# Softmax weights of two attention stages by (head parity, query) x (sequence, key), without zero blocks

## The diff under test

Scores and weights now stand as (head parity, query) by (head pair, sequence, key), 128 x 1024, and the block-diagonal tile with its zeros is gone. Eight transposes of 128 x 128 per tile replace sixteen; afterwards a tile's partitions are (sequence, key), and a value matmul contracts over one sequence's 64 partitions. In stage c the weights are not scaled: the output is multiplied by 1/sum when VectorE reads it from PSUM, and the masked copy of K has four blocks per 64 features instead of eight per 128. In stage d GpSimd scales all rows in place. One copy by ScalarE and one by VectorE bring stage c's transposes from PSUM (two and two before), two by ScalarE those of stage d (four before). Wo's rows are put into the new order of heads on the host. Some semaphores and PSUM banks are named anew.

```diff
 def c_scores(t):
     ...
     for k in range(KC):
         for b in range(2):
-            mm = pe.matmul(bank[2 + k][S * b:S * b + S, :], qkT[:, q, 0, k * P + S * b:k * P + S * b + S],
-                           kbd[:, k, b, :], start=True, stop=True)
+            for par in range(2):
+                for r in range(2):
+                    rows_ = slice(S * r, S * r + S)
+                    mm = pe.matmul(sc_c[S * par:S * par + S, r, k, :, b, :],
+                                   qkT[rows_, q, 0, k * P + S * b:k * P + S * b + S],
+                                   km[rows_, k, par::2, S * b:S * b + S], start=True, stop=True)
 def c_values(t):
     ...
-    for u in range(4):
-        after(pe, (s_cA, s_cD)[u % 2], 2 * t + u // 2 + 1)
-        for h in range(4 * u, 4 * u + 4):
-            mm = pe.matmul(bank[4][:, h * HDC:(h + 1) * HDC], aT[:, h * P:(h + 1) * P],
-                           vs_c[:, t % 4, h * HDC:(h + 1) * HDC], start=True, stop=True)
+    pe.wait_ge(c_cA, t + 1)
+    pe.wait_ge(c_cD, t + 1)
+    after(pe, c_cx, t)
+    after(pe, c_ctc, t)
+    after(pe, res, 2 * NT + t if t else 0)
+    for r in range(2):
+        for k in range(KC):
+            for j in range(2):
+                g = 4 * r + 2 * k + j
+                for par in range(2):
+                    h = 8 * k + 4 * r + 2 * j + par
+                    for b in range(2):
+                        keys = slice(S * b, S * b + S)
+                        mm = pe.matmul(bank[4 + b][S * par:S * par + S, g * HDC:(g + 1) * HDC],
+                                       aTc[keys, q, g * P + S * par:g * P + S * par + S],
+                                       vs_c[keys, t % 4, h * HDC:(h + 1) * HDC], start=True, stop=True)
 # stage c, TensorE, one step: 2 x 4 transposes in place of 4 x 4
-    turn_attn(t2, 2, [(res, 2 * NT + t3 + 1)])
-    turn_attn(t2, 3, [(s_cD, 2 * t2 + 1)])
     c_values(t2)
 # stage c, VectorE: scaling on the way out, at the head of a step
+def c_context(t):
+    dve.wait_ge(c_av, t + 1)
+    dve.wait_ge(c_rs, t + 1)
+    after(dve, c_ct, t)
+    nc.vector.tensor_tensor(cx ..., pv ..., rsum[:, t % 2, :] ..., ALU.mult).then_inc(c_cx, 1)
-def softmax_weights(m):
-    ...
-    nc.vector.tensor_tensor(v, e_v[0:S], over_keys(rsum, slice(0, S)), ALU.mult).then_inc(s_nv, 1)
 def d_scores(t):
-    for h in range(NH):
-        kv = NH + h // (NH // KV)
+    for n in range(NH // 2):
+        kv = NH + n // 2
         for b in range(2):
-            mm = pe.matmul(psc[S * b:S * b + S, h * S:(h + 1) * S], ...)
+            for par in range(2):
+                h = 2 * n + par
+                mm = pe.matmul(psc[S * par:S * par + S, n * P + S * b:n * P + S * b + S], ...)
 def d_values(t):
-    for kv in range(KV):
-        after(pe, (s_cA, s_cD)[kv % 2], 2 * m + kv // 2 + 1)
-        pe.matmul(attn_bank(m, kv), vs[:, m % 2, kv * HD:(kv + 1) * HD],
-                  aT[:, kv * 512:(kv + 1) * 512], start=True, stop=True).then_inc(d_av, 1)
+    pe.wait_ge(s_cA, 2 * t + 2)
+    for g in range(2):
+        for i in range(2):
+            kv = 2 * g + i
+            for b in range(2):
+                keys = slice(S * b, S * b + S)
+                mm = pe.matmul(d_bank(2 * g + b)[:, i * D:(i + 1) * D], vs[keys, t % 2, kv * HD:(kv + 1) * HD],
+                               aT[keys, kv * D:(kv + 1) * D], start=True, stop=True)
+                if i == 1:
+                    mm.then_inc(d_av, 1)
 def d_outs(t, last_values, heads):
-        if h % 4 == 0:
-            pe.wait_ge(d_oD, 4 * t + h // 4 + 1)
+        if h % 8 == 0:
+            pe.wait_ge(d_oD, 4 * t + h // 4 + 2)
 # stage d, GpSimd: all 128 rows, in place
-    v = bd[S:P, m % 2, :].rearrange("p (h k) -> p h k", h=NH)[:, :, S:P]
-    nc.gpsimd.tensor_tensor(v, e_v, r, ALU.mult).then_inc(s_ng, 1)
+    e = eb[:, t % 2, :].rearrange("p (h k) -> p h k", h=NH)
+    nc.gpsimd.tensor_tensor(e, e, r, ALU.mult).then_inc(s_nw, 1)
 # stage c, GpSimd: masked K, 2 instructions of 128 x 512 per tile in place of 4
-    for b in range(2):
-        nc.gpsimd.tensor_tensor(kbd[:, k, b, :] ..., ALU.mult).then_inc(c_kbd, 1)
+    nc.gpsimd.tensor_tensor(km[:, k, :, :] ..., ALU.mult).then_inc(c_km, 1)
```

More of the change, by code:

```diff
@@ L33 @@
 KC = D // P
-KBD_SHARED = 1
+KM_SHARED = 1
 E = 8
@@ L244, in build @@
             sem(n) for n in "b_lg b_log b_th b_gate b_h b_silu b_mul b_t b_tA b_tD b_y b_dif".split())
[L245 to L248, removed]
+        c_qk, c_qkc, c_v, c_vc, c_km, c_sc, c_av, c_cx, c_ct, c_ctc, c_wo = (
+            sem(n) for n in "c_qk c_qkc c_v c_vc c_km c_sc c_av c_cx c_ct c_ctc c_wo".split())
+        c_sub, c_exp, c_rs, c_t, c_cA, c_cD = (sem(n) for n in "c_sub c_exp c_rs c_t c_cA c_cD".split())
+        s_sub, s_exp, s_rs, s_nw, s_t, s_cA = (sem(n) for n in "s_sub s_exp s_rs s_nw s_t s_cA".split())
         d_z, d_ss, d_ms, d_rms, d_pj, d_rope, d_radd, d_vc, d_T, d_qc, d_sc, d_av, d_oA, d_oD, d_wo, d_xp = (
@@ L272, in at, with c_bank, d_bank, o_part @@
             return per * (j + LEAD) + g + 1
-        def attn_bank(m, u):
-            return bank[((7, 6, 5, 6) if m < NT else (4, 5, 7, 6))[u]]
+        def c_bank(u):
+            return bank[6 + u]
+        def d_bank(u):
+            return bank[(4, 5, 7, 6)[u]]
+        def o_part(i, u):
+            return oT[i].rearrange("x (n b k) -> x n b k", n=NH, b=2)[:, u // 2 * 8:u // 2 * 8 + 8, u % 2, :]
+        aTc = aT[:, :].rearrange("p (q n) -> p q n", q=2)
+        sc_c = psc[:, :].rearrange("x (r c j b k) -> x r c j b k", r=2, c=KC, j=2, b=2)
         def proj_bank(g):
@@ L470, in _, with c_turn_attn @@
                     b_turn(t1, 1)
[L473 to L477, removed]
+            def c_turn_attn(t, u):
+                pe.wait_ge(c_exp, t + 1)
+                after(pe, (c_cA, c_cD)[u], t)
                 for i in range(4):
-                    h = 4 * u + i
-                    mm = pe.transpose(attn_bank(m, u)[:, i * P:(i + 1) * P], bd[:, m % 2, h * P:(h + 1) * P], ident)
-                mm.then_inc(s_t, 1)
+                    g = 4 * u + i
+                    mm = pe.transpose(c_bank(u)[:, i * P:(i + 1) * P], eb[:, t % 2, g * P:(g + 1) * P], ident)
+                mm.then_inc(c_t, 1)
             def c_project(t):
@@ L523, in c_turn @@
                 pe.wait_ge(c_cx, t + 1)
[L524 to L527, removed]
+                for b in range(2):
+                    mm = pe.transpose(bank[4][:, D + b * P:D + (b + 1) * P], cx[:, b * P:(b + 1) * P], ident)
                 mm.then_inc(c_ct, 1)
@@ L583, in d_turn @@
                             (d_qc, 5 * t + 3))[g])
-                if g < 2:
-                    after(pe, (s_cD, s_cA)[g], 2 * (NT + t - 1))
+                if t == 0 and g < 2:
+                    pe.wait_ge((c_cA, c_cD)[g], NT)
                 for i in range(4):
@@ L589, in d_turn, with d_turn_attn @@
                 mm.then_inc(d_T, 1)
+            def d_turn_attn(t, u, guard):
+                pe.wait_ge(s_nw, t + 1)
+                for g in guard:
+                    after(pe, *g)
+                for i in range(4):
+                    n = 4 * u + i
+                    mm = pe.transpose(d_bank(u)[:, i * P:(i + 1) * P], eb[:, t % 2, n * P:(n + 1) * P], ident)
+                mm.then_inc(s_t, 1)
             def d_scores(t):
                 pe.wait_ge(d_qc, 5 * t + 5)
-                pe.wait_ge(s_sub, NT + t)
+                if t == 0:
+                    pe.wait_ge(c_sub, NT)
+                after(pe, s_sub, t)
                 pe.wait_ge(masked, 2)
@@ L598, in d_scores @@
                               half(ident_h), causal, start=True, stop=False)
-                for h in range(NH):
-                    kv = NH + h // (NH // KV)
+                for n in range(NH // 2):
+                    kv = NH + n // 2
                     for b in range(2):
[L602 to L605, removed]
+                        for par in range(2):
+                            h = 2 * n + par
+                            mm = pe.matmul(psc[S * par:S * par + S, n * P + S * b:n * P + S * b + S],
+                                           qT[:, h * P + S * b:h * P + S * b + S],
+                                           qT[:, kv * P + S * b:kv * P + S * b + S],
+                                           start=False, stop=(n % 4 == 3 and b == 1))
                 mm.then_inc(d_sc, 1)
             def d_values(t):
-                m = NT + t
                 pe.wait_ge(d_vc, t + 1)
-                for kv in range(KV):
-                    after(pe, (s_cA, s_cD)[kv % 2], 2 * m + kv // 2 + 1)
-                    pe.matmul(attn_bank(m, kv), vs[:, m % 2, kv * HD:(kv + 1) * HD],
-                              aT[:, kv * 512:(kv + 1) * 512], start=True, stop=True).then_inc(d_av, 1)
+                pe.wait_ge(s_cA, 2 * t + 2)
+                for g in range(2):
+                    for i in range(2):
+                        kv = 2 * g + i
+                        for b in range(2):
```

(102 more changed lines are left out.)

92 lines of the change are left out of this document (33 added, 59 removed).

## The program it belongs to

```
x = x + sigmoid_attention(layernorm(x), ctx)               # stage a
x = x + moe_ffn(layernorm(x))          # 8 experts, top 2, hidden 176     (stage b)
x = x + cross_attention(layernorm(x), ctx)                 # stage c
x = x + layer_ffn(layernorm(x))                            # stages d, e, f

cross_attention:  Q, K, V = q Wq+bq, kv Wk+bk, kv Wv+bv    # 16 heads of 16
                  softmax(Q K^T / 4) V, joined, Wo + bo    # each sequence by itself, 64 x 64 per head
layer_ffn:        h = rmsnorm(x);  q (16 heads of 128), k, v (4 heads of 128) = h wq, h wk, h wv
                  rope on q and k;  causal softmax(q k^T / sqrt(128)) v, joined, wo, + residual
                  rmsnorm, router over 8 experts, top 2, hidden 896 (silu(h w1) * h w3) w2, + residual
```

## Where the time went without the edit

| | before |
|---|---|
| measured, median of 3 runs | 768.93 us (766.37 to 771.11) |
| span of the profiled execution | 770.7 us |
| PE (TensorE matmul) busy | 683.6 us, 89% |
| PEld (weight load) busy | 529.4 us, 69% |
| DVE (VectorE) busy | 386.0 us, 50% |
| ACT (ScalarE) busy | 235.0 us, 30% |
| POOL (GpSimd) busy | 209.3 us, 27% |
| chain that ended last, by engine | PE 62%, DVE 14%, issue 8%, POOL 7%, DMA 6%, ACT 2% |

### One profiled run, no edit

The page is one execution under the profiler, slowest core; times in us unless marked ns, Lnnn a source line. Parts: engine busy times, 40 slices in busy tenths (PEclk is TensorE's granted clock), DMA queues, the critical chain, the costliest instruction groups (busy, mean ns, idle before and its releaser), DMA issues.

```text
span 770.7 us, 12556 instructions
## 1 busy us (share of the span) xinstructions
PE 683.6 (89%) x4030; PEld 529.4 (69%) x4031; DVE 386.0 (50%) x856; ACT 235.0 (30%) x480; POOL 209.3 (27%) x259
## 2 busy tenths in 40 slices
PE   6799999967999988899998998878499999999991
PEld 4499999945777676687776776766266666666661
DVE  4765465437577556765696786753411111111114
ACT  2632232214334224235324324333122222222220
POOL 2101010026546423533544534522101111011110
PEclk9989999988789777999999999997599999999996
DMA  8499000060000000000000000212203333344105
GB/s 336 167 238 199 2 1 1 1 271 3 0 1 1 1 1 1 1 1 1 1 15 16 0 15 15 93 66 92 107 28 109 141 142 148 155 170 162 35 21 171
DMA packets 21169, 56.43 MB, mean 73 GB/s; under 512 B 3104, under 2 KB 16032, under 8 KB 19456
## 3 DMA queue, kind: packets, MB, share of 16 engines
q1 hardware_dynamic: 19440, 51.19, 20.1%
q0 software_dynamic: 1680, 4.60, 1.6%
HBM read 77.49 MB, written 14.07 MB: 119 GB/s over the span
## 4 chain that ended last, share of the span: by engine, by line
PE 62%; DVE 14%; issue 8%; POOL 7%; DMA 6%; ACT 2%; SPq 0%; DVEq 0%; POOLq 0%; ACTq 0%
PE p L367 9%; PE p L709 7%; PE psc L709 7%; PE p L725 6%; POOL R L1535 6%; PE p L518 4%; DMA WM<-in_w_f_dram 4%; PE psc L367 4%; PE p L480 3%; PE p L624 2%; PE psc L507 2%; PE psc L602 2%; PE p L613 2%; DVE mx L1161 2%; PE p L492 1%
## 5 line engine op out<-in xcount | busy, mean ns | idle before, releaser
L1400 DVE TENSOR_TENSOR R<-R,psc 128x448 f32<-128x448 f32 x40 | 24.9, 621 | 125.3 <-PE psc L709 122.1
L367 PE MATMUL p<-WM_halves,xT_halves 128*128 128x352 f32 (+1 forms) x224 | 73.9, 378 | 0.0
L709 PE MATMUL p<-WM,R 128*128 (+1 forms) x160 | 69.0, 554 | 2.6 <-DMA WM<-in_w_f_dram 2.1
L709 PE MATMUL psc<-WM,R 128*128 (+1 forms) x160 | 67.9, 548 | 0.0
L1476 POOL TENSOR_TENSOR bd<-e_sb,rsum 64x1024 f32<-64x1024 f32 x16 | 40.8, 2552 | 97.7 <-DVE rsum L1170 97.7
L725 PE MATMUL p<-WM,R 128*128 x266 | 60.5, 379 | 0.0
L1535 POOL TENSOR_TENSOR R<-R 128x512 f32<-128x512 f32 x40 | 51.0, 1289 | 32.5 <-DVE R L1276 19.7
L725 PEld LDWEIGHTS p<-WM,R 128*128 128x128 f32 x266 | 50.7, 190 | 12.8 <-issue 7.0
L970 ACT COPY R<-p 128x384 f32<-128x384 f32 (+1 forms) x39 | 20.7, 530 | 108.4 <-PE p L718 108.4
L624 PE MATMUL p<-WM_halves,R_halves 128*128 128x256 f32 x384 | 50.7, 289 | 3.1 <-DVE R_halves L1337 3.1
L624 PEld LDWEIGHTS p<-WM_halves,R_halves 128*128 128x128 f32 x384 | 47.2, 192 | 8.4 <-issue 8.4
(11 more groups left out here) (193 smaller groups left out, 1388.1 us busy)
## 6 DMA issues: line engine op xcount, KB each, us to landing
WM<-in_w_f_dram SPq DMA_DIRECT2D x21, 2688.0 KB, 10.1
slots<-cst SPq DMA_DIRECT2D x64, 128.5 KB, 6.5
WM<-in_w_qkv_dram SPq DMA_DIRECT2D x1, 3072.0 KB, 11.2
WM<-in_w_b_dram SPq DMA_DIRECT2D x1, 2816.0 KB, 12.2
R<-slots SPq DMA_DIRECT2D x21, 128.5 KB, 2.1
WQ<-in_ctx_a_dram SPq DMA_DIRECT2D x8, 256.0 KB, 4.4
WM<-in_w_o_dram SPq DMA_DIRECT2D x1, 2048.0 KB, 15.7
WQ<-expert_out SPq DMA_DIRECT2D x8, 256.0 KB, 4.7
```

Of the source, the lines that this page charges most:

```text
L367: mm = pe.matmul(out, half(a), half(b), start=(n == 0), stop=(n == len(terms) - 1))
L709: mm = pe.matmul(bank[2 * w + n][:, 0:HF], hsT[:, u, k * P:(k + 1) * P], WM[:, bass.ds(slot + o, HF)], start=(k == 0), stop=(k == KC - 1))
L1400: nc.vector.tensor_tensor(act_f[:, u, n * HF:(n + 1) * HF], silu_f[:, n, :], bank[2 + n][:, 0:HF], ALU.mult).then_inc(f_mul, 1)
```

## Expected

The prediction took both attention stages to be close to bound by TensorE. Savings of 22 us in the cross-attention and 10 us in the self-attention, off 769 us, gave 737 us, range 721 to 755.

## On the chip

Change in run time: -6.2%.

The changed kernel takes 722.09 us (median of 4 runs, 718.82 to 724.85) against 767.86 us for the kernel before in the same series: 45.8 us less, a ratio of 0.938 (95% interval 0.934 to 0.942). The forecast was 737 us, 14.9 us more than measured.

The account below looks back on a forecast made before the run.

Parts of the forecast that it names:

- the price of the value matmuls: Cross-attention: 64 quarter-array value instructions take 2.1 us in place of 32 taking 3.64 us, 1.5 us less a step.
- The second mis-sized term: Cross-attention scores: 32 instructions of 128 columns take about the present 1.94 us, or half if quarters overlap.
- 2.8 were forecast: Cross-attention: saving taken per step, from a span of 2.7 to 3.7 us; 22 us over eight steps.
- the 13.5 us average step: Cross-attention before the change: length of each of seven steps, reckoned from value matmuls at 190.5 to 288.9 us.
- Transposes: Cross-attention: eight of sixteen transposes go from TensorE in each step, eight costing 1.23 us.
- VectorE: allowed for as room: Cross-attention: VectorE must allow TensorE's saving; one copy and half a softmax multiply go, a short scaling of values comes.
- The self-attention: right size, in part by luck: Self-attention: eight transposes go, 1.34 us; values keep their columns; 1.3 us in eight steps gives 10 us.
- The way to the other side: Quarter-array instructions don't overlap and cost what full ones do: 66 us lost against 10 saved, 825 us; slower chance 0.07.

## Review

### Why the prediction was right in direction and too small in size

**The main cause.** The gain comes from the cross-attention (40.0 of 50.5 us between the two profiled executions), and there mostly from its value matmuls working in all four quarters of the array at once. In the changed kernel 64 instructions of 64 x 64 take 1.12 us per tile. With only their order changed, so that each quarter's sixteen follow one another, they took 3.28 us and more, and the kernel 748.8 us instead of 722.1: 26.7 of the 45.8 us were given back by the order alone, a lower granted clock included. A smaller instruction by itself is worth little: 61 in turn took 3.28 us, 54 ns each, so 64 take nearly as long as the 32 full-array ones before (114 ns each).

The Trainium skill, TensorEngine Tiling (Array Packing), section Key Properties, says that different tiles of the array can load weights and multiply in parallel. The trace agrees: 1.12 us in the interleaved order against 3.28 in turn.

**The step that failed: the price of the value matmuls.** The forecast put 64 of them at 2.1 us, from the self-attention's scores, 32 ns each. Those work in two halves of the array, with 64 columns each; the new values work in four quarters, with 16, and took 1.12 us, 17.5 ns each. The saving was 2.5 us a step and not 1.5. It was larger still on the mean of the eight groups, 4.3 us before and 1.3 after: the 3.64 us that the forecast started from was the shortest group, at the upper clock.

**The second mis-sized term: the scores.** The forecast let them stay at 1.94 us or fall by half, and summed with little of the latter. They fell to 1.11 us. With only the scores issued quarter by quarter they took 2.54 us and the kernel 723.2 us: with the other changes in place their overlap is worth at most about 1 us, within the runs' spread, since TensorE waits for VectorE anyway.

**Put at nothing: the clock.** The 1.94 us was a row at the upper clock: six of the eight score groups before took 2.80 to 3.68 us, one of them in a stretch with a granted clock of 0.50 (1.2 GHz). Steps before took 12.8 us at a granted clock of 1.00 and 15.0 us at 0.77; after, 9.0 at 1.00. So at one clock a step lost 3.8 us where 2.8 were forecast, and of the 13.5 us average step that the forecast started from a part was clock that the change gave back; no term of the sum stood for it. An estimate from these steps: the five full steps before, 190.5 to 262.7 us, took 72.2 us, 8.2 more than five of 12.8 us, so up to about 8 of the 40.0 us may be clock.

**Put at nothing: the start of the stage.** 8.5 of the 40.0 us came before the first value matmul, where the forecast, which multiplied a step by eight, had no term. In the traces GpSimd's masked copy of K for the second tile takes 2.08 us in place of 4.04, TensorE's wait of 2.76 us for it is gone, and these scores take 1.10 us in place of 2.80. No run puts GpSimd's work back, so how the 8.5 us divide stays open.

**Transposes: right as work, not as time.** Eight fewer transposes were counted at 1.2 us a step. They did go, 1.04 us, but doing the eight twice in the changed kernel left it at 721.1 us. TensorE now waits 0.85 to 1.3 us for VectorE's residual add at that place.

**VectorE: allowed for as room, not priced.** The forecast only asked whether VectorE would let TensorE go faster. In the changed kernel VectorE's work stands on the path: putting back its multiply of 64 x 1024, 1.22 us a tile, took the kernel to 732.1 us, 10 us more.

**The parts together.** With values and scores of the cross-attention issued quarter by quarter and its eight transposes done twice the kernel took 750.7 us, 28.6 us more than changed. From the first to the last value matmul of the cross-attention it then took 97.4 us, against 98.4 in the kernel before and 66.1 in the changed one, at the same granted clock as before (0.82). So these three parts of TensorE's work, with the clock that goes with them, bring back 31.3 of the 32.3 us gained there. VectorE's 10 us do not come on top: they are what the multiply would take back from the gain, not a further part of it. The other gains, 8.5 us at the start of the stage and 10.1 in the self-attention, were not put back by any run, but for some 1.6 us of the start. The single prices can't be divided further, since the granted clock moved between the runs (over the same stretch 0.89 in the changed kernel, 0.70 with the values alone in turn, 0.82 with all three).

**The self-attention: right size, in part by luck.** Forecast 10 us, from eight transposes alone; measured 193.9 - 183.8 = 10.1 us. But its values, said to keep their time, fell from 3.68 to 2.1 us a tile, some 12.6 us over eight tiles, and the output matmuls behind them now wait 15.3 us in all for VectorE's low parts (3.1 before), about as much more. TensorE's waits for GpSimd's rope sums fell from 10.7 to 3.1 us. The one test of this, the values issued in another order, left their time at 2.1 us and so decided nothing; that the transposes are the 10 us isn't shown by any run.

**The way to the other side.** Slower was priced at 825 us, from small instructions that don't overlap and cost what full ones do. They do overlap, and one by itself costs less than half of a full one (values 54 ns against 114, scores 79 against 242 when issued in turn); with all three parts of TensorE's work put back the kernel still took 750.7 us.

### What to carry to other kernels

Where a matmul uses only 64 rows and 64 columns of the array, order the instructions so that neighbours fall into different quarters of the array: here that order was worth 26.7 us with the same instructions, the clock that went with it included. Price such instructions from a row with the same number of parts at work, and read a stage's rows at both clocks before summing: a single step at the upper clock hides what the others pay. Look at the filling of a pipeline by itself too: here 8.5 us lay there, before the first of the instructions that had been priced. Once one engine's work shrinks this far, look for the engine that ends last next: here VectorE, where 1.2 us a tile cost 10 us while eight transposes on TensorE cost nothing.

### What the runs showed of the hardware that was not expected

- The granted clock fell to 0.50 without any gap in TensorE's work: before the scores at 224.34 us in the kernel before, TensorE had been busy with 16-column value matmuls for the whole 4.47 us ahead. It fell in the same place when the quarter instructions were issued in turn (0.90 over the values, 0.50 over the scores behind them), and in the changed kernel it was 1.00 at the values and scores of the step at 220.59 us. But the same work of the kernel before ran at 1.00 throughout in the step at 234.92 us, so it doesn't lower the clock each time. Which property of that work lowers it wasn't tried.
- Matmuls can start ahead of earlier ones of the program: with the values in turn, score matmuls, which stand behind all 64 values in the program, have records that start at 213.91 us, before values that start at 214.02 and 214.23. Three scores go ahead, and the first three of the program are for the three quarters that the last sixteen values leave free; that the quarter is the reason is argued from this, not tested. The Trainium skill, TensorE: Matmul & The Clock Gate, section The mechanism, states that matmuls start and end strictly in order; the records of this case differ, and here the measurement decides.
- Eight times the columns cost twice the time: 64 value instructions of 16 columns took 1.12 us (17.5 ns each), 32 score instructions of 128 columns 1.11 us (35 ns each). The Trainium skill, TensorEngine Tiling (Array Packing), section Instruction Overhead, states a floor of about 60 cycles for each matmul, below which fewer columns don't help. The two durations would fit a floor, but no run here measures one. Another reading is left open: each of these value instructions loads weights of its own, and weight loads were running for all of the 3.40 us of the values in turn and for 3.57 of 3.60 us at the full-array values of before (234.90 to 238.50), so the loads may set the pace.
